# Three tiles' norm statistics taken in the stage in front, and the first feed-forward weights loaded and partly split during the quantised product

### Which function is being tuned?

```python
def _layernorm(x, axis=-1, eps=1e-05):
    m = jnp.mean(x, axis=axis, keepdims=True)
    v = jnp.var(x, axis=axis, keepdims=True)
    return (x - m) / jnp.sqrt(v + eps)
...
    x = x + jnp.tanh(g_xattn[0]) * _L0_xattn_ref(_layernorm(x, axis=-1), ctx_4096, ...)
    x = x + jnp.tanh(g_ffn[0]) * _L0_ffn_ref(_layernorm(x, axis=-1), ...)
    x = x + jnp.tanh(g_xattn[1]) * _L1_xattn_ref(_layernorm(x, axis=-1), ctx_4096, ...)
    x = x + jnp.tanh(g_ffn[1]) * _L1_ffn_ref(_layernorm(x, axis=-1), ...)
...
    x = x + jnp.tanh(g_ffn[3]) * _L3_ffn_ref(_layernorm(x, axis=-1), ...)
```

### What does the change do?

The norm objects are all made in `build`, and each stage gets its own (`ln`) and the next one's (`following`). In every stage but the last, VectorE takes the statistics of tiles 0, 1 and 2 of the next norm, and the mean and variance of tiles 0 and 1: in the quantised product and the feed-forward stages the statistics of tile t - 1 behind the addition to tile t, in the attention stages those of a tile behind its own last addition. GpSimd makes the reciprocal deviations of tiles 0 and 1 as its last work of the stage. The next stage begins with the statistics of tile 3 and the rest. In `l2x` the transposes stand before the last two context pieces (`ln_piece` is 6, elsewhere 8). The two buffers of the output weights of `l2x` and `l3x`, one of which lies in the memory of the normed x, swap their order. The three weights of `l0f` are loaded at the end of the DMA queue of the quantised product, where the first of them is split too. In `l0f` the query product moves behind the first quarter of the down product, and the scores behind the second quarter.

```diff
@@ LayerNorm @@
-    def vector_norm(self, dve):
+    def vector_stats(self, dve, t):
         c = self.c
-        for t in range(NT + 1):
-            if t < NT:
-                dve.bn_stats(c.stats[:, t, :], c.x[:, t, :]).then_inc(self.stats_done, 1)
-            if t:
-                self.wait_stats(dve, self.STATS[t - 1])
-                dve.bn_aggr(c.meanvar[:, t - 1, :], c.stats[:, t - 1, :]).then_inc(self.stats_done, 1)
+        if t < NT:
+            dve.bn_stats(c.stats[:, t, :], c.x[:, t, :]).then_inc(self.stats_done, 1)
+        if t:
+            self.wait_stats(dve, self.STATS[t - 1])
+            dve.bn_aggr(c.meanvar[:, t - 1, :], c.stats[:, t - 1, :]).then_inc(self.stats_done, 1)
+
+    def vector_scale(self, dve):
+        c = self.c
         self.wait_stats(dve, 2 * NT)
         for t in range(NT):
             self.wait_rstd(dve, 2 * t + 2)
             dve.tensor_scalar(c.xn[:, t, :], c.x[:, t, :], c.meanvar[:, t, 0:1], c.rstd[:, t:t + 1],
                               ALU.subtract, ALU.mult).then_inc(self.normed, 1)
 
-    def gpsimd(self, pool):
+    def vector_norm(self, dve):
+        for t in range(NT + 1):
+            self.vector_stats(dve, t)
+        self.vector_scale(dve)
+
+    def vector_added(self, dve, t):
+        if t:
+            dve.wait_ge(self.added, self.added_before + t)
+            self.vector_stats(dve, t - 1)
+
+    def vector_rest(self, dve):
+        self.vector_stats(dve, NT - 1)
+        self.vector_stats(dve, NT)
+        self.vector_scale(dve)
+
+    def gpsimd(self, pool, tiles=range(NT)):
         c = self.c
-        for t in range(NT):
+        for t in tiles:
...
@@ setup_and_quant_product, sync @@
                 sp.dma_start(ctxT_raw[:], a["context_T"]).then_inc(loaded_ctxT, 16)
+                w.load(sp, 0, a["l0_down"])
+                w.load(sp, 1, a["l0_worg"])
+                w.load(sp, 2, a["l0_up"])
@@ gpsimd @@
                 ln.gpsimd(pool)
+                w.low(pool, 0)
+                following.gpsimd(pool, range(2))
@@ scalar @@
                     act.activation(q1T[:, d, :], c.bank(d), ACT.Copy).then_inc(q1T_done, 1)
+                w.scalar_hi(act, 0)
@@ vector @@
                     dve.scalar_tensor_tensor(c.x[:, t, :], tmp[:, t, :], gss[:, 0:1], c.x[:, t, :],
-                                             ALU.mult, ALU.add)
+                                             ALU.mult, ALU.add).then_inc(following.added, 1)
+                    following.vector_added(dve, t)
@@ Attention @@
-              [w[0:HD, h, :] for w in self.wos[q // 4 % 2]], h == 0 or q < self.SCALED,
+              [w[0:HD, h, :] for w in self.wos[(self.G - 1 - q // 4) % 2]], h == 0 or q < self.SCALED,
...
     def pe_next_piece(self, pe, p, ln):
 
+        if p == self.ln_piece:
+            ln.tensor_turn(pe)
         if p == 4 * 2:
-            ln.tensor_turn(pe)
             ln.wait_parts(pe)
...
         dve.scalar_tensor_tensor(c.x[:, t, :], c.bank(self.wo_bank(q, h)), scale, c.x[:, t, :],
                                  ALU.mult, ALU.add).then_inc(self.x_done, 1)
+        if self.Q - NT <= q < self.Q - 1 and h == GROUP - 1:
+            self.wait(dve, self.x_done, self.adds(q, h))
+            following.vector_stats(dve, t)
 
...
-    def vector(self, dve, ln):
-        ln.vector_norm(dve)
+    def vector(self, dve, ln, following):
+        ln.vector_rest(dve)
...
-                    self.gpsimd(pool, ln)
+                    ln.gpsimd(pool, range(2, NT))
+                    self.gpsimd(pool)
+                    following.gpsimd(pool, range(2))
@@ lora_experts @@
-                w.load(sp, 0, a["l0_down"])
                 sp.dma_start(wq[:], a["l0_wq"]).then_inc(small, 16)
                 sp.dma_start(keys[:], a["l0_keys"]).then_inc(small, 16)
-                w.load(sp, 1, a["l0_worg"])
-                w.load(sp, 2, a["l0_up"])
...
-                ln.gpsimd(pool)
-                for i in range(3):
+                ln.gpsimd(pool, range(2, NT))
+                for i in (1, 2):
                     w.low(pool, i)
...
                 after.first_lo(pool)
+                following.gpsimd(pool, range(2))
...
-                w.scalar_hi(act, 0)
                 ln.scalar_hi(act)
...
-                ln.vector_norm(dve)
+                ln.vector_rest(dve)
                 ln.vector_lo(dve)
...
                     dve.scalar_tensor_tensor(c.x[:, t, :], c.bank(4 + t), c.gates[:, 1:2], c.x[:, t, :],
-                                             ALU.mult, ALU.add)
+                                             ALU.mult, ALU.add).then_inc(following.added, 1)
+                    following.vector_added(dve, t)
...
                 pe.wait_ge(mean_done, DC)
-                pe.wait_ge(small, 32)
-                for d in range(DC):
-                    last = pe.matmul(c.bank(4, NB), wq[:, d, :], xm[:, d, :], start=d == 0, stop=d == DC - 1)
-                last.then_inc(q_done, 1)
                 w.wait(pe, 0)
                 for m in range(M):
+                    if m == 1:
+                        pe.wait_ge(small, 32)
+                        for d in range(DC):
+                            last = pe.matmul(c.bank(4, NB), wq[:, d, :], xm[:, d, :], start=d == 0, stop=d == DC - 1)
+                        last.then_inc(q_done, 1)
...
-                    if m == 0:
+                    if m == 1:
                         pe.wait_ge(q_rep, NB)
```

More of the change, by code:

```diff
@@ L53, in __init__ @@
         self.norms = self.turns = self.chained = 0
+        self.streamed = 0
         self.chain_done = self.sem("chain_done")
@@ L84, with __init__ @@
 class LayerNorm:
-    def __init__(self, core, turn=True):
+    def __init__(self, core, turn=True, streamed=False):
         self.c, self.n, self.turns = core, core.norms, core.turns
@@ L96, in __init__ @@
             core.ln_sems = [core.sem(f"ln_{s}") for s in (
-                "stats_done", "rstd_done", "normed", "turned", "hi_done", "lo_done")]
-        self.stats_done, self.rstd_done, self.normed, self.turned, self.hi_done, self.lo_done = core.ln_sems
+                "stats_done", "rstd_done", "normed", "turned", "hi_done", "lo_done", "added")]
+        self.stats_done, self.rstd_done, self.normed, self.turned, self.hi_done, self.lo_done, self.added = \
+            core.ln_sems
+        self.added_before = NT * core.streamed
+        core.streamed += streamed
     def wait_stats(self, eng, k):
@@ L949, in dve_output_low, with dve_add @@
         dve.tensor_tensor(low, made, high, ALU.subtract).then_inc(self.o_lo, 1)
-    def dve_add(self, dve, q, h):
+    def dve_add(self, dve, q, h, following):
         c, t = self.c, q % 4
@@ L980, in vector @@
             for q, h in late[1:] if s % 4 == 0 and not self.rope else late:
-                self.dve_add(dve, q, h)
+                self.dve_add(dve, q, h, following)
             if 0 <= s < self.U:
@@ L1026, in pool_split_wo @@
         self.wait(pool, self.wo_hi, 2 * r + part + 1)
-        high, low = (w[0:self.HD, heads, :] for w in self.wos[r % 2])
+        high, low = (w[0:self.HD, heads, :] for w in self.wos[(self.G - 1 - r) % 2])
         pool.tensor_tensor(low, self.wo_raw[0:self.HD, heads, :], high, ALU.subtract).then_inc(self.wo_lo, 1)
@@ L1144, in first_lo, with run @@
             self.pool_split_qkv(pool, 0, part)
-    def run(self, w_o, extra):
-        c, HD, KB, ln = self.c, self.HD, self.KB, LayerNorm(self.c)
+    def run(self, w_o, extra, ln, following):
+        c, HD, KB = self.c, self.HD, self.KB
         self.w_o = w_o
+        self.ln_piece = 6 if self.rope else 8
         self.ln_slot = 4 - self.LEAD
@@ L1203, in _ @@
                 def _(dve):
-                    self.vector(dve, ln)
+                    self.vector(dve, ln, following)
                 @block.tensor
@@ L1254, in lora_experts @@
     with ExitStack() as st:
[L1255 to L1258, removed]
+        down, worg, up = (item[1:3] for item in w.items)
         sb = lambda name, shape, dt=F32: c.sb(f"l0f_{name}", shape, dt, st)
@@ L1655, in _, with routed_experts @@
                     last.then_inc(out_done, 1)
-def routed_experts(nc, core, a):
+def routed_experts(nc, core, a, ln):
     c, E, M = core, 3, D // P
     VIS = int(SQ * 0.3)
-    ln = LayerNorm(c)
     S = lambda n: c.sem(f"l3f_{n}")
@@ L1921, in build @@
         core = Core(nc, ctx)
+        lns = [LayerNorm(core, i > 0, i in (1, 2, 4, 6)) for i in range(8)]
         l1x = Attention(core, "l1x", 2, 8, 128, True, a["l1_qkv"], norm=True)
@@ L1924, in build @@
             ctxT_raw = core.sb("context_T_raw", [P, DC, NB * SC], ctx=st)
-            setup_and_quant_product(nc, core, a, ctxT_raw)
-            lora_experts(nc, core, a, l1x, ctxT_raw)
-        l1x.run(a["l1_wo"], {"qw": a["l1_qw"], "kw": a["l1_kw"]})
+            l0f_w = Pieces(core, "l0f", st)
+            l0f_w.add("down", [P, DC, 8 * 64])
+            l0f_w.add("worg", [P, DC, D])
+            l0f_w.add("up", [P, 8 * 64 // P, D])
```

(13 more changed lines are left out.)

17 lines of the change are left out of this document (6 added, 11 removed).

### What does the profiler show before the change?

The page is one execution under the profiler, slowest core; times in us unless marked ns, Lnnn a source line. Parts: engine busy times, 40 slices in busy tenths (PEclk is TensorE's granted clock), DMA queues, the critical chain, the costliest instruction groups (busy, mean ns, idle before and its releaser), DMA issues. The chain is left out here.

```text
span 1712.3 us, 27568 instructions
## 1 busy us (share of the span) xinstructions
PE 1551.4 (91%) x9560; PEld 929.5 (54%) x9560; DVE 1192.2 (70%) x2211; ACT 1085.3 (63%) x1934; POOL 999.1 (58%) x693
## 2 busy tenths in 40 slices
PE   3998999999999997888989999999976899999778
PEld 1475666666666643344545555555423777675333
DVE  7447778778787787764567776777744577779763
ACT  3368877778778773432487778777852476667261
POOL 2647867758677573443476667666542275656161
PEclk8999999999999999899999999999998999999888
DMA  5115646456464455502145454544441176565520
GB/s 212 37 53 127 157 84 158 109 128 152 89 158 104 98 126 108 199 0 91 47 112 140 116 134 104 136 115 99 103 97 62 47 155 132 109 123 119 148 86 25
DMA packets 245754, 188.30 MB, mean 110 GB/s; under 512 B 23744, under 2 KB 237120, under 8 KB 238320
## 3 DMA queue, kind: packets, MB, share of 16 engines
q1 hardware_dynamic: 236768, 146.17, 36.9%
q10 hardware_dynamic: 8848, 40.37, 7.4%
HBM read 76.35 MB, written 1.05 MB: 45 GB/s over the span
## 5 line engine op out<-in xcount | busy, mean ns | idle before, releaser
L1017 POOL TENSOR_TENSOR l1x_probs<-l1x_exp,l1x_probs 128x768 bf16<-128x768 f32 x128 | 233.3, 1826 | 97.4 <-ACT l1x_probs L726 97.3
L1017 POOL TENSOR_TENSOR l2x_probs<-l2x_exp,l2x_probs 128x512 bf16<-128x512 f32 x128 | 164.0, 1282 | 81.0 <-ACT l2x_probs L726 80.6
L718 ACT ACTIVATE l1x_exp<-psum,l1x_exp_bias,l1x_q_scale 128x768 f32<-128x768 f32 x128 | 126.5, 988 | 114.6 <-DVE l1x_exp_bias L908 113.4
L31 PE MATMUL psum<-round_weights_hi,context_T_hi 128*128 128x256 bf16 (+1 forms) x640 | 172.8, 270 | 11.7 <-PEq L1570 6.1
L1022 POOL TENSOR_TENSOR round_weights_lo<-round_weights,round_weights_hi 128x1024 bf16<-128x1024 f32 (+1 forms) x60 | 124.2, 2074 | 92.6 <-ACT round_weights_hi L759 92.6
L32 PE MATMUL psum<-round_weights_lo,context_T_hi 128*128 128x256 bf16 (+1 forms) x640 | 172.7, 270 | 0.0
L33 PE MATMUL psum<-round_weights_hi,context_T_lo 128*128 128x256 bf16 (+1 forms) x640 | 172.6, 270 | 0.0
L1017 POOL TENSOR_TENSOR l3x_probs<-l3x_exp,l3x_probs 128x768 bf16<-128x768 f32 x64 | 116.2, 1823 | 61.5 <-ACT l3x_probs L726 61.4
L718 ACT ACTIVATE l2x_exp<-l2x_exp,l2x_exp_bias 128x512 f32<-128x512 f32 x128 | 92.0, 719 | 89.2 <-DVE l2x_exp_bias L900 88.4
L726 ACT ACTIVATE l1x_probs<-l1x_exp 128x768 bf16<-128x768 f32 x128 | 136.7, 1068 | 1.0
L906 DVE TENSOR_REDUCE l1x_score_max<-psum 128x1 f32<-128x768 f32 x128 | 121.8, 952 | 11.8 <-PE psum L33 11.8
(11 more groups left out here) (387 smaller groups left out, 4763.7 us busy)
## 6 DMA issues: line engine op xcount, KB each, us to landing
l1x_pT<-l1x_prob_blocks SPq DMA_DIRECT2D x504, 96.0 KB, 2.3
l2x_pT<-l2x_prob_blocks SPq DMA_DIRECT2D x504, 64.0 KB, 2.0
l3x_pT<-l3x_prob_blocks SPq DMA_DIRECT2D x248, 96.0 KB, 2.3
round_weights<-l_qkv_dram ACTq DMA_DIRECT2D x12, 1536.0 KB, 6.8
l1x_wo_raw<-l_wo_dram ACTq DMA_DIRECT2D x7, 1024.0 KB, 4.8
l2x_wo_raw<-l_wo_dram ACTq DMA_DIRECT2D x7, 1024.0 KB, 5.6
round_weights<-l_qkv_dram SPq DMA_DIRECT2D x4, 1536.0 KB, 9.9
l3f_w_raw<-l_w_dram SPq DMA_DIRECT2D x6, 1024.0 KB, 12.4
```

What stands on the lines that cost most here:

```text
L31: pe.matmul(out, lh, rh, start=first, stop=False)
L718: act.activation(E[:], E[:] if self.rope else c.ps[:, lo:hi], ACT.Exp, bias=self.bias[:, i:i + 1], scale=scale, accum_out=self.sums[:, i:i ...
L1017: pool.tensor_tensor(low, self.E[u % 3][:], high, ALU.subtract).then_inc(self.p_lo, 1)
```

### How long did it take before?

| | before |
|---|---|
| time, median of 3 | 1715.87 us (1711.99 to 1716.81) |
| profiled execution: time / span | 1714.09 us / 1712.3 us |
| TensorE (PE) busy | 1551.4 us, 91% |
| VectorE (DVE) busy | 1192.2 us, 70% |
| ScalarE (ACT) busy | 1085.3 us, 63% |
| GpSimd (POOL) busy | 999.1 us, 58% |
| mean granted TensorE clock | 0.962 |

### What happened to the run time?

New time over old: 1.0046, so close to no change.

| | before | after |
|---|---|---|
| time, median of 20 runs each | 1714.13 us (1711.49 to 1720.99) | 1721.44 us (1718.64 to 1729.31) |
| ratio, with its 95% interval | | 1.0046 [1.0036, 1.0056] |
| profiled execution: time / span | 1714.09 / 1712.3 us | 1721.0 / 1719.2 us |
| mean granted TensorE clock | 0.962 | 0.957 |

The kernel became slower by 0.46%, 7.3 us between the medians. The page of the kernel after, its parts 1 and 2, hardly shows it: VectorE is busy 4.4 us more than before. TensorE seems busy 3.8 us less, but 131 of its 9560 products are missing from this trace; its weight loads, all there, took 2.0 us more.

A forecast was written before the change was run, and what follows sets the result against it. The prediction took VectorE to set the chain across each stage border. About -8 us at feed-forward starts and +13.5 at stage ends gave about +5.5, 1721.4 us from 1715.87, between 1714 and 1727.

The forecast's parts named there:

- The ends that VectorE sets: Ends ahead of attention stages: added statistics, aggregates and GpSimd power cost +1.7 us at the first, +3.3 at the others.
- The term that was mis-sized: Quantised product: GpSimd's split of the first feed-forward weight beside VectorE costs perhaps 0.5 us, besides +3.3 for the norm work.
- The heads: Feed-forward starts: TensorE waits less for the shortened norm, 2.6, 1.5, 2.2 and 1.7 us, about -8 us.
- Moving the query products only reorders TensorE: First feed-forward stage: putting the query products behind the first down product only reorders TensorE; no time was put down.
- That attention starts gain nothing: Attention starts: context products cover the norm, and at 802 the mask's load ends VectorE's wait; no gain.
- The ends of the attention stages: Attention ends: early statistics cost +0.9 us at 682, nothing at 1291 (a gap takes them), +0.5 at 1615.
- The strongest way to the other side: TensorE sets the ends, added statistics hide, four feed-forward starts come 2.2 us earlier each: 1707 us; over 0.3% faster: 0.13.

### Why was the prediction right, and which of its terms were not?

**The outcome and its main cause.** The kernel became 0.46% slower (ratio 1.0046 [1.0036, 1.0056]; 1721.44 us was measured and 1721.4 forecast). The main cause: in front of each of the three attention stages the change puts three statistics, two aggregates and a GpSimd power into a stage end that VectorE sets, and takes them from a stage start where TensorE has products of the context to do and doesn't wait for the norm. The three ends grew by 1.70, 2.94 and 2.94 us, 7.58 together. The quantised product grew by 5.81 more, of which 3.2 us is a stall behind a GpSimd split and 2.60 the statistics and the power, and two ends of attention stages by 1.19; the feed-forward starts gave only 8.9 us back. With the norms of the three attention stages back at their own start alone the ratio was 1.0010 [0.9994, 1.0026], and of two kernels on one chip that differ in nothing else (in both, the first weight's split had gone back into its own stage, behind the scalings) the one with these norms back took 1711.9 us and the other 1719.5 (ratios to before 0.9989 [0.9976, 1.0002] and 1.0038 [1.0025, 1.0052]).

**The ends that VectorE sets** were forecast at 3.3 us each ahead of the second and third attention stage and 1.7 us ahead of the first. They measured 2.94, 2.94 and 1.70. The reasoning held in its parts. Three statistics and two aggregates added 1.95 us to VectorE's work where 2.3 was put, since neighbours overlap in the rows (a statistic of 0.69 us and the aggregate behind it start 0.60 us apart). GpSimd's power behind the last aggregate is on the chain: with tile 1's power left to the next stage all four such borders became 0.99 us shorter, for a forecast of 1.0. At the end of the quantised product 3.3 was forecast for the same work and 2.60 measured.

**The term that was mis-sized** is the GpSimd split of the first feed-forward weight beside VectorE in the quantised product, put at "perhaps 0.5". It cost 3.2 us there: a VectorE cast of 0.43 us was issued 0.23 us behind the 4.11 us split and took 4.17. With the split back in its own stage the quantised product was 3.76 us shorter; but then the split began 0.07 us ahead of VectorE's last scaling, which took 4.27 us instead of 0.55, and the time was 1724.5 us. The forecast took the split for a slowdown spread over its neighbours; the traces show that the later instruction stood still until the earlier one, of the other engine, had ended. All together the quantised product grew by 5.81 us where 3.8 was forecast.

**The heads** were forecast at -8 us and measured -8.9, but not in the forecast places. The norm itself is 3.70 us instead of 5.84, for 3.6 forecast. The gated feed-forward stage gained 2.84 (2.2 forecast), 2.15 of it by the norm and 0.7 later, between 15 and 27 us into the stage. The last stage gained 3.32 (1.7 forecast), but only 2.15 of it is the norm's: the rest came where TensorE had a granted clock of 0.96 instead of 0.77 (15 to 25 us into the stage) and 0.92 instead of 0.75 (55 to 66 us), and a kernel that made every norm whole at its own start, with this stage's code as before the change, had 0.87 and 0.84 there and was 1.46 us shorter too. So about 1.2 us of the measured gain is the granted clock's and not the norm's, which is luck. The sparse stage gained only 0.78 of 1.5: it was 1.8 us ahead for its first 10 us, then its first products waited for a small load that lands 9.4 us into the stage (0.3) and took 5.72 instead of 5.21 us. The first feed-forward stage gained 1.96 of 2.6.

**"Moving the query products only reorders TensorE"** missed. The first feed-forward stage's down products began 3.9 us earlier, after 10.6 instead of 14.5 us, and 2 of them were given back: all 12 products of the first quarter ran 0.43 us apart (the level of 1.2 GHz) instead of 9 or 10 of them, the query product of 1.04 us now stands inside them, and the scores come one quarter later, so that TensorE waited 1.17 instead of 0.76 us for the coefficients. In the kernel that made every norm whole at its own start and kept this order, that wait was 2.03 us, the products behind it began no sooner than before the change (27.82 and 27.85 us into the stage), and eight of them ran 0.43 us apart at once afterwards, which made the stage 1.67 us longer than before. So the order is not neutral: it puts the coefficients later, and the next products wait for them. No run took the order alone.

**That attention starts gain nothing** was right for the masked stage: VectorE's wait for the mask grew from 2.10 to 4.54 us; the load was issued 0.4 us later, and the operation behind it started 0.3 us later. It was right for the first: where the granted clock was 1.00 for its first 19 us, its first key's low half came 20.46 us into the stage with the early statistics and 20.61 with the whole norm. It was right for the third too: its first key's low half came 19.61 us after the stage's start before, 19.51 with the change, and 19.53 in a kernel that kept the weight loads and the other orders but made every norm whole at its own start. The 2.14 us that the saved norm lost there bought 0.1.

**The ends of the attention stages** were forecast at 0.9, 0 and 0.5 us and measured 0.78, 0 and 0.41.

**The strongest way to the other side**, 1707 us with ends that TensorE sets, did not come about: in each of the three ends ahead of an attention stage the added operations came out as stage length.

**Errors that cancelled.** The sum was forecast at +13.5 for the ends and the quantised product and -8 for the heads. Measured were +14.6, -8.9, and +1.6 in the attention stages' insides, for which no term stood. That is +7.3 us where +5.5 was forecast. Too little was put down for the split (2.7 us) and nothing for the attention stages' insides (1.6); too much for the statistics in front of the quantised product's end and of two others (1.4) and for the attention ends (0.2), and the gain came out 0.9 larger. These leave 1.8. The range was met by a mechanism that holds and by errors that happened to offset each other, and the forecast time was met to the decimal only because the kernel before, 1715.87 us in the three runs that the sum started from, took 1714.13 in the twenty that it was compared in. The 1.6 is no price of the change that the runs bear out. Two kernels whose attention stages have the same code (the first weight's split moved back, with and without its wait) were only 0.1 and 0.3 us over before in these insides, and a third, which differs by one power fewer in front, was 2.5 us under. About 0.8 of the 1.6 lies 51 us into the first attention stage, where the granted clock was 0.50 for 3 us; the kernel with the split alone moved had 1.00 there and lost nothing. What chooses the granted clock stays open.

### What carries over to other kernels?

Before work is moved over a barrier, see who sets the end that it goes to and who waits at the start that it leaves: here the move shortened the norm by 1.8 to 2.15 us at each of the four feed-forward starts, where TensorE waits for the norm, and cost 3.8 us in all at the ends in front of them; at the ends ahead of attention stages it cost 7.6 us, and their starts gained 0.1 or 0.15 us each at an equal granted clock. The kernel that kept only the first kind, with the early split undone, wasn't shown to be faster than the kernel before, though (0.9989 [0.9976, 1.0002]). Stop a hand-over at an engine that is about to be free anyway: a last GpSimd power behind VectorE's last aggregate alone was 1 us per border. And treat a long GpSimd operation as something that can hold a short VectorE operation for its whole length; put it behind a wait, or beside operations that the trace shows unharmed (here a VectorE subtraction with one operand in PSUM kept its 0.69 us beside a split of 4.07).

### What did the runs show of the hardware?

**A stall that a shift of phase switches on.** In the third attention stage a VectorE `tensor_scalar` on 128x4 numbers takes 0.19 us when it is issued 0.37 us ahead of a GpSimd split of 96x1024 numbers, as with the change. In the kernel with the attention norms back at their own start the split came first by 0.13 us (1389.51 and 1389.64), and the same operation took 3.78 us; with no early statistics at all the split came 0.37 us first and it took 3.55. It outlasted the split of 2.12 us and held until the GpSimd operation behind it, 1.80 us, was over too. Nothing had been changed at that place, and the stage was about 4 us longer: a quarter of a per cent that belongs to no edit. The rule of the Trainium skill, "SBUF — State Buffer", section "Who interferes with whom", that "issue order, not op shape, decides who blocks" agrees with these rows, down to an operation of four numbers a partition. It has the pair of ports kept for one whole instruction; in these rows the hold went on through the next GpSimd instruction as well.

**The clock ahead of an attention stage's first keys.** The windows of the kernel after in the first 19 us of the first attention stage, and then those of the kernel with the attention norms back at their own start (columns: stretch, length, busy us and count of TensorE, its weight loads, VectorE, ScalarE and GpSimd, granted clock, DMA share, GB/s):

```profile
87.40:96.40 9.00, 8.81 (x64) 7.24 (x64) 4.62 (x12) 2.54 (x7) 1.96 (x4) 0.81 0.77 293
96.40:106.40 10.00, 8.12 (x74) 7.13 (x75) 3.91 (x6) 4.86 (x12) 2.56 (x3) 1.00 0.01 2
```

```profile
85.40:94.40 9.00, 7.37 (x64) 6.39 (x64) 7.99 (x19) 3.38 (x8) 3.35 (x8) 1.00 0.77 289
94.40:104.40 10.00, 9.56 (x87) 8.47 (x88) 2.46 (x4) 5.57 (x14) 2.78 (x3) 1.00 0.02 7
```

The same 64 products took 8.81 us of TensorE at a granted clock of 0.81 and 7.37 at 1.00, and in the second stretch 74 products stand against 87. Before the change the grants were 1.00 and 0.83, with 72 products in the second stretch. The whole norm doesn't decide it: the kernel before and the one with the attention norms back have it both, and got 0.83 and 1.00. Nor do the early statistics: the kernel with one power fewer in front has them and got 1.00 in both stretches, with 89 products in the second. At the third attention stage it went the other way, 1.00 before and after the change and 0.66 for 5 us with the attention norms back. Each such drop is 1.3 to 1.7 us (0.17 of 10 us, 0.34 of 5), and no run here tells what chose between them, so a difference of that size between two kernels with these stages isn't to be read as the price of an edit before the granted clock of the stretch has been looked at.
